# Scan result and gate with channels on partitions, the mean taken off behind the output projection

## Chip, cores and metric

One Trainium2 chip, all 8 cores. Each core runs the same program on its own batch element (256 rows of 128 values); there is no traffic between cores. The metric is the device time in microseconds of the slowest core.

## The reference

Three blocks in series on x of 8 x 256 x 128, with residuals and layer norms around them. Only the first, a Mamba-like block, is touched:

```python
xz = hidden_states @ in_proj_w.T ; x, z = split(xz, 2)      # 256 channels each
x = silu(causal_conv4(x) + conv_b)
dt = softplus(x @ dt_w.T + dt_b)                             # 4 heads
Bm, Cm = x @ B_w.T, x @ C_w.T                                # per head, 64 states
# per head, over time:
h = exp(-exp(A_log) * dt) * h + dt * B_t * x_t
y_t = h . C_t + D * x_t
y = (y - mean(y)) * rsqrt(var(y) + 1e-5) * ln_w + ln_b       # over 256 channels
output = (y * silu(z)) @ out_proj_w.T
```

Behind it come a mixture of 9 feed-forward units (one shared, eight experts with two picked per row), a latent attention with 16 heads, and the same mixture again. The feed-forward weights are multiplied in f32 split into a high and a low part.

## The kernel before

All engines' programs are written out by hand, with semaphores between them. A core's 256 rows are two tiles (C = 2) of P = 128 rows. T = 256; DI = 256 channels are KI = 2 groups of 128; there are NH = 4 heads of HP = 64 channels. PSUM is one tensor PS of 8 banks of 512 f32.

**Scan.** It is done as a masked matrix product. VectorE makes for each head the decays dec (256 + 128 columns: first tile of sources against all times, second tile against its own times) and multiplies them with B C^T into mix (`weigh`, L1243), one semaphore step s_mix a head. TensorE then has y with rows (time) on partitions: it starts banks 0 and 1 with D x (skip, L807) and adds mix^T times xdt head by head, 64 columns a matmul (`y_first`, `y_second`, L812 to L817).

**Gate and norm.** z_act = silu(z) has rows on partitions. For each tile VectorE takes statistics of y (L1255, L1257) and makes gated = (y - mean) * z_act (L1259). TensorE turns the gated rows (`turned_rows`, L845), ScalarE or VectorE copies them to SBUF (L544, L1262), and `output` (L851) multiplies them with wo_w = out_proj * ln_w. The part of ln_b needs the turned gate: `turned_gate` (L830), a copy (L540), `norm_biases` (L837) with wo_b = out_proj * ln_b. VectorE adds the bias part to X (`add_bias`, L1298) and then output times yrs = 1/sqrt(var) (`add_output`, L1303).

**Behind it.** Statistics of X (`row_stats` L1308, `row_moments` L1312), ScalarE's Ln and Exp for the root (`ln_root`, L494 and L496), xn (L1188), its transposes (L892), their high part XH (L1330) and low part XL (L1332), and the first expert matmul (L901). TensorE does in between small products of the attention's weights (L860), turns X (L726) and runs four bf16 matmuls on zeros to keep its clock (`keep_clock`, L720).

**The other engines.** SyncE's queue loads the experts' weights one after another, each load behind a wait on the front stage. ScalarE rounds the first two to their high part while the scan runs (`round_high`, L501), and GpSimd makes the low parts (`take_low`, L356) in order, part by part, and ahead of that the weight products wo_b and wo_w (L407).

Of the kernel before, what the change touches and what calls it, by code (L numbers as in the profile page):

```python
# [24 lines left out]
P = 128  # L25
# [5 lines left out]
def hybrid_kernel(nc, x, front_w, gate_in_w, mamba_w, moe_w, latent_w, low_w, w_o_t, out):  # L31
# [22 lines left out]
    with ExitStack() as ctx:  # L54
# [92 lines left out]
        z_act = sb("z_act", [P, C, DI], stack=mamba)  # L147
# [9 lines left out]
        wo_b = sb("wo_b", [P, KI, D], stack=mamba)  # L157
        z_t = sb("z_t", [P, C, DI], stack=mamba)
# [6 lines left out]
        gated = sb("gated", [P, C, DI], stack=mamba)  # L165
        g_t = sb("g_t", [P, C, DI], stack=mamba)
# [35 lines left out]
        s_z = sem("s_z"); s_zt_ps = sem("s_zt_ps"); s_zt = sem("s_zt"); s_wo = sem("s_wo");  # L202
# [7 lines left out]
        s_ob_ps = sem("s_ob_ps"); s_gated = sem("s_gated"); s_gt_ps = sem("s_gt_ps"); s_gt = sem("s_gt"); s_gt_d = sem("s_gt_d"); s_o_ps = sem("s_o_ps")  # L210
# [27 lines left out]
        def rows(c):  # L238
            return slice(c * P, (c + 1) * P)
# [66 lines left out]
        def _(sp):  # L306
# [18 lines left out]
            sp.wait_ge(s_gated, C)  # L325
# [21 lines left out]
        def _(pool):  # L347
# [138 lines left out]
        def _(act):  # L486
# [16 lines left out]
            def mamba_act():  # L503
# [14 lines left out]
                act.activation(z_act[:, :, :], PS[:, 4, :].rearrange("p (c n) -> p c n", c=C), ACT.Silu).then_inc(s_z, 1)  # L518
# [19 lines left out]
                def turned_gate(c):  # L538
                    act.wait_ge(s_zt_ps, c + 1)
                    act.copy(z_t[:, c, :], PS[:, 5 + c, 0:DI]).then_inc(s_zt, 1)  # L540
# [173 lines left out]
        def _(pe):  # L714
# [14 lines left out]
            def mamba_pe():  # L729
# [21 lines left out]
                for c in range(C):  # L751
                    first = TAPS - 1 + c * P
                    mm = pe.matmul(PS[:, 4, c * DI:(c + 1) * DI], xn_t[:, first:first + P], w_gate_s[:, :],
                                   start=True, stop=True)
# [50 lines left out]
                for c in range(C):  # L805
                    for k in range(KI):
                        pe.matmul(PS[:, c, k * P:(k + 1) * P], xs_t[:, k, rows(c)], skip_d[:, k, :], start=k == 0, stop=False)  # L807

                def y_first(h):
                    pe.wait_ge(s_mix, h + 1)  # L810
                    own = slice(h * HP, (h + 1) * HP)
                    return pe.matmul(PS[:, 0, own], mix[:, h, 0:P], xdt[:, 0, own], start=False, stop=h == NH - 1)  # L812

                def y_second(h):
                    own = slice(h * HP, (h + 1) * HP)
                    pe.matmul(PS[:, 1, own], mix[:, h, P:T], xdt[:, 0, own], start=False, stop=False)
                    return pe.matmul(PS[:, 1, own], mix[:, h, T:DEC], xdt[:, 1, own], start=False, stop=h == NH - 1)  # L817

                y_first(0)
                y_second(0)  # L820
                y_first(1)
                y_second(1)
                y_first(2)
                y_first(3).then_inc(s_y_ps, 1)
                y_second(2)
                y_second(3).then_inc(s_y_ps, 1)

                def turned_gate(c):
                    for k in range(KI):
                        mm = pe.transpose(PS[:, 5 + c, k * P:(k + 1) * P], z_act[:, c, k * P:(k + 1) * P], eye)  # L830
                    mm.then_inc(s_zt_ps, 1)

                def norm_biases(c):

                    pe.wait_ge(s_zt, c + 1)
                    for k in range(KI):
                        mm = pe.matmul(PS[:, (4, 7)[c], c * D:(c + 1) * D], z_t[:, c, k * P:(k + 1) * P], wo_b[:, k, :],  # L837
                                       start=k == 0, stop=k == KI - 1)
                    mm.then_inc(s_ob_ps, 1)


                def turned_rows(c):
                    pe.wait_ge(s_gated, c + 1)
                    for k in range(KI):
                        mm = pe.transpose(PS[:, 2 + c, k * P:(k + 1) * P], gated[:, c, k * P:(k + 1) * P], eye)  # L845
                    mm.then_inc(s_gt_ps, 1)

                def output(c):
                    pe.wait_ge((s_gt, s_gt_d)[c], 1)
                    for k in range(KI):  # L850
                        mm = pe.matmul(PS[:, 5 + c, 0:D], g_t[:, c, k * P:(k + 1) * P], wo_w[:, k, :],  # L851
                                       start=k == 0, stop=k == KI - 1)
                    mm.then_inc(s_o_ps, 1)
# [8 lines left out]

                turned_gate(0)
                turned_rows(0)
                turned_gate(1)
                pe.wait_ge(s_wo, KI)
                norm_biases(0)
                pe.wait_ge(s_wo, 2 * KI)
                turned_rows(1)
                output(0)  # L870
                norm_biases(1)
                output(1)
                attention_products()
# [304 lines left out]
        def _(dve):  # L1178
# [72 lines left out]

            def gate_rows():
                for c in range(C):
                    dve.wait_ge(s_y_ps, c + 1)
                    dve.bn_stats(yst[:, c, :], PS[:, c, 0:DI]).then_inc(s_yst, 1)  # L1255
                    dve.wait_ge(s_yst, c + 1)
                    dve.bn_aggr(ymv[:, c, :], yst[:, c, :]).then_inc(s_ymv, 1)  # L1257
                    dve.wait_ge(s_ymv, c + 1)
                    dve.scalar_tensor_tensor(gated[:, c, :], PS[:, c, 0:DI], ymv[:, c, 0:1], z_act[:, c, :],  # L1259
                                             ALU.subtract, ALU.mult).then_inc(s_gated, 1)  # L1260
                dve.wait_ge(s_gt_ps, C)
                dve.tensor_copy(g_t[:, 1, :], PS[:, 3, 0:DI]).then_inc(s_gt_d, 1)  # L1262

            def mamba_dve():
# [30 lines left out]
                dve.wait_ge(s_yrs, 1)  # L1295
                def add_bias(c):
                    dve.wait_ge(s_ob_ps, c + 1)
                    dve.tensor_tensor(X[:, c, :], X[:, c, :], PS[:, (4, 7)[c], c * D:(c + 1) * D], ALU.add).then_inc(s_xb, 1)  # L1298

                def add_output(c):  # L1300
                    dve.wait_ge(s_o_ps, c + 1)
                    dve.wait_ge(s_xb, c + 1)
                    dve.scalar_tensor_tensor(X[:, c, :], PS[:, 5 + c, 0:D], yrs[:, c:c + 1], X[:, c, :],  # L1303
# [10 lines left out]
                add_bias(0)  # L1314
                add_output(0)
                add_bias(1)
# [259 lines left out]
```

## Time and profile before

| | us |
|---|---|
| median of 3 runs (lowest, highest) | 114.86 (114.67, 115.03) |
| the profiled execution, slowest core | 115.21 |
| span of its slowest core, 7 (the eight: 111.9 to 113.5) | 113.5 |
| TensorE busy | 106.6 (94%) |
| VectorE busy | 79.8 (70%) |
| ScalarE busy | 77.9 (69%) |
| GpSimd busy | 51.7 (46%) |

Times in the trace are from the span's start. An engine's busy time overlaps that of the others. TensorE's matmuls are pipelined: in a stream, the start of the next tells more than the duration of one. An f32 matmul shows as two records, a transpose as one. VectorE and ScalarE overlap consecutive instructions in the same way when the second awaits nothing.

### The profile page before, as it was taken

Reading aid. Unit: us, or ns where it says so; the run is one execution under the profiler, and the core shown is the slowest. Engines: PE = TensorE matmul, PEld = TensorE weight load, DVE = VectorE, ACT = ScalarE, POOL = GpSimd, SP = SyncE. Lnnn points to the kernel's source line nnn. Section 1 sums busy time; section 2 is a strip of 40 time slices with the busy share of each in tenths; the row PEclk is TensorE's granted clock in tenths of the full one; section 3 lists DMA queues with packets and bytes.
Section 4 is the critical chain, followed back from the end, with each engine's and each line's share of the span. In section 5 each row is a group of like instructions: output and inputs, shape, how many; then the busy total and the mean of one; then the engine's idle time right before and its main releaser. Section 6 shows DMA issues by size and latency. Waiting matters only on the chain.

```text
span 113.5 us, 2340 instructions; the slowest of 8 cores (111.9 to 113.5 us)
## 1 busy us (share of the span) xinstructions
PE 106.6 (94%) x812; PEld 89.2 (79%) x812; DVE 79.8 (70%) x225; ACT 77.9 (69%) x176; POOL 51.7 (46%) x76
## 2 busy tenths in 40 slices
PE   5999999999999999999999789999989999999990
PEld 2378689877999999999775355667469999999980
DVE  2564699776487469999756968944655895796782
ACT  2455734529899999978267875785287987767740
POOL 6388004999999988999601385460000000000000
PEclk9999999999999888999999999999999999889999
DMA  1960059972673291000000000000000003600001
GB/s 49 132 207 0 0 152 363 273 215 116 194 259 114 9 304 56 3 6 0 0 0 0 3 0 6 0 0 0 6 0 0 0 3 116 262 0 0 0 0 46
DMA packets 3083, 8.20 MB, mean 72 GB/s; under 512 B 608, under 2 KB 1280, under 8 KB 3072
## 3 DMA queue, kind: packets, MB, share of 16 engines
q1 hardware_dynamic: 2768, 7.86, 22.7%
q10 hardware_dynamic: 304, 0.20, 0.9%
q8 instruction: 6, 0.10, 0.3%
q14 instruction: 5, 0.04, 0.1%
HBM read 7.91 MB, written 0.15 MB: 71 GB/s over the span
## 4 chain that ended last, share of the span: by engine, by line
PE 82%; DVE 6%; ACT 6%; issue 2%; DVEq 1%; POOL 1%; ACTq 0%; POOLq 0%
PE PS L901 8%; PE PS L935 8%; PE PS L906 8%; PE PS L720 8%; PE PS L902 8%; PE PS L937 8%; PE PS L936 8%; PE PS L1100 3%; PE PS L1081 2%; PE PS L996 2%; PE PS L748 2%; PE PS L1071 2%; PE PS L1046 1%; PE PS L769 1%; ACT L489 1%
## 5 line engine op out<-in xcount | busy, mean ns | idle before, releaser
L1338 DVE TENSOR_TENSOR h_lo<-PS,h_hi 128x512 fp32r<-128x512 f32 x34 | 23.1, 685 | 9.8 <-ACT PS L571 9.5
L356 POOL TENSOR_TENSOR w_lo<-raw,w_hi 128x512 fp32r<-128x512 f32 x18 | 22.9, 1288 | 8.9 <-ACT w_hi L501 8.3
L570 ACT ACTIVATE h_hi<-PS 128x512 fp32r<-128x512 f32 (+1 forms) x38 | 22.3, 586 | 5.4 <-PE PS L906 5.3
L901 PE MATMUL PS<-XH,w_hi 128*128 128x256 f32 x72 | 20.9, 291 | 0.4 <-DVE XH L1330 0.4
L935 PE MATMUL PS<-h_hi,w_hi 128*128 128x256 f32 x72 | 20.7, 288 | 0.0
L571 ACT ACTIVATE PS<-PS 128x512 f32<-128x512 f32 x34 | 20.7, 609 | 0.0
L906 PE MATMUL PS<-XL,w_hi 128*128 128x256 f32 x72 | 20.7, 288 | 0.0
L937 PE MATMUL PS<-h_lo,w_hi 128*128 128x256 f32 x72 | 20.5, 285 | 0.0
L936 PE MATMUL PS<-h_hi,w_lo 128*128 128x256 f32 x72 | 20.5, 285 | 0.0
L902 PE MATMUL PS<-XH,w_lo 128*128 128x256 f32 x72 | 20.5, 285 | 0.0
L901 PEld LDWEIGHTS PS<-XH,w_hi 128*128 128x128 f32 x72 | 14.1, 196 | 0.6 <-DVE XH L1330 0.6
L935 PEld LDWEIGHTS PS<-h_hi,w_hi 128*128 128x128 f32 x72 | 14.1, 195 | 0.2
L902 PEld LDWEIGHTS PS<-XH,w_lo 128*128 128x128 f32 x72 | 14.1, 196 | 0.0
L906 PEld LDWEIGHTS PS<-XL,w_hi 128*128 128x128 f32 x72 | 14.1, 196 | 0.0
L937 PEld LDWEIGHTS PS<-h_lo,w_hi 128*128 128x128 f32 x72 | 14.1, 195 | 0.0
L936 PEld LDWEIGHTS PS<-h_hi,w_lo 128*128 128x128 f32 x72 | 14.1, 195 | 0.0
L720 PE MATMUL PS<-still 128*128 128x512 bf16 (+1 forms) x43 | 12.8, 438 | 1.3 <-DVE still L1265 1.3
L720 PEld LDWEIGHTS PS<-still 128*128 128x128 bf16 x43 | 4.4, 109 | 6.0 <-issue 2.2
L501 ACT CAST w_hi<-raw 128x512 fp32r<-128x512 f32 x12 | 7.4, 631 | 1.8 <-DMA raw<-moe_w 1.8
L1394 DVE TENSOR_TENSOR acc<-acc,gy 128x256 f32<-128x256 f32 x14 | 7.4, 526 | 0.1
L1389 DVE TENSOR_TENSOR gy<-gates_b,PS 128x256 f32<-128x256 f32 x14 | 5.8, 414 | 1.7 <-DMA gates_b<-gates_d 0.9
L456 POOL TENSOR_SCALAR_AFFINE_SELECT probs<-probs 128x512 f32<-128x512 f32 x6 | 3.8, 635 | 3.9 <-ACT probs L697 2.3
(238 smaller groups left out, 203.0 us busy)
## 6 DMA issues: line engine op xcount, KB each, us to landing
raw<-moe_w SPq DMA_DIRECT2D x9, 512.0 KB, 4.6
gates_b<-gates_d SPq DMA_DIRECT2D x2, 768.0 KB, 5.7
mamba_s<-mamba_w SPq DMA_DIRECT2D x1, 662.0 KB, 5.8
gates_b<-gates_d SPq DMA_DIRECT2D x2, 256.0 KB, 4.2
w_gate_s<-gate_in_w SPq DMA_DIRECT2D x1, 128.0 KB, 4.4
front_s<-front_w SPq DMA_DIRECT2D x1, 67.0 KB, 3.2
front_s<-front_w ACTq DMA_DIRECT2D x1, 67.0 KB, 3.7
X<-x SPq DMA_DIRECT2D x1, 64.0 KB, 2.1
```

The costliest lines, as they stand in the source:

```text
L356: pool.tensor_tensor(w_lo[:, k, part, :], raw[:, k, part, :], w_hi[:, k, part, :].bitcast(F32), ALU.subtract).then_inc(s_w_lo, 1)
L501: act.copy(w_hi[:, k, part, :], raw[:, k, part, :]).then_inc(s_hi_a, 1)
L570: act.activation(h_hi[:, n % RING, cols], PS[:, n % RING, cols], ACT.Silu)
L571: act.activation(whole(n, cols), PS[:, n % RING, cols], ACT.Silu).then_inc(m_hi[m], 1)
L720: pe.matmul(PS[:, bank, 0:cols], still[:, 0:P], still[:, 0:cols], start=True, stop=True)
L901: pe.matmul(o, hi, XH[:, :], start=True, stop=False)
L902: pe.matmul(o, lo, XH[:, :], start=False, stop=False)
L906: return pe.matmul(o, hi, XL[:, :], start=False, stop=True)
L935: pe.matmul(o, hi, a_hi, start=h == 0 and i == 0, stop=False)
L936: pe.matmul(o, lo, a_hi, start=False, stop=False)
L937: mm = pe.matmul(o, hi, a_lo, start=False, stop=h == 1 and i == 1)
L1338: dve.tensor_tensor(h_lo[:, n % RING, cols], whole(n, cols), h_hi[:, n % RING, cols].bitcast(F32), ALU.subtract).then_inc(m_lo[m], 1)
```

## The change

z_act, y and gated have channels on partitions (KI groups of 128, by 256 times). The gate projection takes the weights as stationary and x as moving operand. The scan takes xdt of a head as stationary operand and mix as moving one; the two heads of a channel group write to partitions 0 to 63 and 64 to 127 of one bank. Gating is y * z_act with no mean taken off, and gated is at once the stationary operand of the output projection. The mean is over partitions now, so y is copied to SBUF by ScalarE and turned back by TensorE for bn_stats alone.

Since (y - m) g W = y g W - m (g W), a new product `gate_alone` has g times the weights -out_proj*ln_w and out_proj*ln_b side by side (wo_z, 256 columns): the second half is the bias part, the first is multiplied with the mean (`mean_part`) and added to the output (`less_mean`). GpSimd makes 6 weight products instead of 4, ScalarE does round_high(1, 1) after the two copies of y instead of before them, and both tiles' gating must be done before the first output.

```diff
@@ ScalarE
-                for k in range(EARLY):
-                    for part in range(2):
-                        round_high(k, part)
-                turned_gate(0)
-                act.wait_ge(s_gt_ps, 1)
-                act.copy(g_t[:, 0, :], PS[:, 2, 0:DI]).then_inc(s_gt, 1)
-                turned_gate(1)
+                def scanned(k):
+                    act.wait_ge(s_y_ps, k + 1)
+                    act.copy(y_t[:, k, :], PS[:, k, 0:T]).then_inc(s_yc, 1)
+                round_high(0, 0)
+                round_high(0, 1)
+                round_high(1, 0)
+                for k in range(KI):
+                    scanned(k)
+                round_high(1, 1)
@@ GpSimd
-                for t, by in ((wo_b, ln_bs_s), (wo_w, ln_ws_s)):
-                    for k in range(KI):
-                        pool.tensor_scalar(t[:, k, :], w_out_s[:, k, :], by[:, k:k + 1], None, ALU.mult).then_inc(s_wo, 1)
+                for k in range(KI):
+                    pool.tensor_scalar(wo_z[:, k, 0, :], w_out_s[:, k, :], ln_ws_s[:, k:k + 1], -1.0, ALU.mult,
+                                       ALU.mult).then_inc(s_wo, 1)
+                    pool.tensor_scalar(wo_z[:, k, 1, :], w_out_s[:, k, :], ln_bs_s[:, k:k + 1], None, ALU.mult).then_inc(s_wo, 1)
+                for k in range(KI):
+                    pool.tensor_scalar(wo_w[:, k, :], w_out_s[:, k, :], ln_ws_s[:, k:k + 1], None, ALU.mult).then_inc(s_wo, 1)
@@ TensorE
-                for c in range(C):
+                for k in range(KI):
+                    pe.matmul(PS[:, k, 0:T], skip_d[:, k, :], xs_t[:, k, :], start=True, stop=False)
+                def gate_alone(c, k):
+                    mm = pe.matmul(PS[:, 4 + c, 0:2 * D], z_act[:, k, rows(c)], wo_z[:, k, :, :].rearrange("p a n -> p (a n)"),
+                                   start=k == 0, stop=k == KI - 1)
+                    if k == KI - 1:
+                        mm.then_inc(s_ob_ps, 1)
+                def scan_rows(k):
+                    pe.wait_ge(s_mix, 2 * (k + 1))
+                    for i in range(2):
+                        own = slice((2 * k + i) * HP, (2 * k + i + 1) * HP)
+                        pe.matmul(PS[lanes[i], k, 0:T], xdt[:, 0, own], mix[:, 2 * k + i, 0:T], start=False, stop=False)
+                    for i in range(2):
+                        own = slice((2 * k + i) * HP, (2 * k + i + 1) * HP)
+                        mm = pe.matmul(PS[lanes[i], k, P:T], xdt[:, 1, own], mix[:, 2 * k + i, T:DEC], start=False, stop=True)
+                    mm.then_inc(s_y_ps, 1)
+                def turned_scan(k):
+                    pe.wait_ge(s_yc, k + 1)
+                    for c in range(C):
+                        mm = pe.transpose(PS[:, 2 + c, k * P:(k + 1) * P], y_t[:, k, rows(c)], eye)
+                        if k == KI - 1:
+                            mm.then_inc(s_yr_ps, 1)
+                def output(c):
                     for k in range(KI):
+                        mm = pe.matmul(PS[:, 6 + c, 0:D], gated[:, k, rows(c)], wo_w[:, k, :], start=k == 0, stop=k == KI - 1)
                     mm.then_inc(s_o_ps, 1)
...
+                pe.wait_ge(s_mix, 1)
+                pe.wait_ge(s_wo, 2 * KI)
+                gate_alone(0, 0)
+                gate_alone(0, 1)
+                scan_rows(0)
+                scan_rows(1)
+                turned_scan(0)
+                gate_alone(1, 0)
+                turned_scan(1)
+                gate_alone(1, 1)
+                pe.wait_ge(s_gated, KI)
+                pe.wait_ge(s_wo, 3 * KI)
+                output(0)
                 output(1)
+                pe.wait_ge(s_yst, C)
                 attention_products()
@@ VectorE
             def gate_rows():
+                def gate(k):
+                    dve.wait_ge(s_yc, k + 1)
+                    dve.tensor_tensor(gated[:, k, :], PS[:, k, 0:T], z_act[:, k, :], ALU.mult).then_inc(s_gated, 1)
+                gate(0)
+                add_bias(0)
+                gate(1)
                 for c in range(C):
+                    dve.wait_ge(s_yr_ps, c + 1)
+                    dve.bn_stats(yst[:, c, :], PS[:, 2 + c, 0:DI]).then_inc(s_yst, 1)
+                for c in range(C):
                     dve.wait_ge(s_yst, c + 1)
                     dve.bn_aggr(ymv[:, c, :], yst[:, c, :]).then_inc(s_ymv, 1)
+                    if c == 0:
+                        add_bias(1)
...
+                def mean_part(c):
+                    dve.wait_ge(s_ymv, c + 1)
+                    dve.tensor_scalar(y_mean[:, c, :], PS[:, 4 + c, 0:D], ymv[:, c, 0:1], None, ALU.mult).then_inc(s_mean, 1)
+                def less_mean(c):
+                    dve.wait_ge(s_mean, c + 1)
+                    dve.wait_ge(s_o_ps, c + 1)
+                    dve.tensor_tensor(PS[:, 6 + c, D:2 * D], y_mean[:, c, :], PS[:, 6 + c, 0:D], ALU.add).then_inc(s_less, 1)
...
-                add_bias(0)
+                mean_part(0)
+                mean_part(1)
+                less_mean(0)
+                less_mean(1)
+                dve.wait_ge(s_yrs, 1)
                 add_output(0)
-                add_bias(1)
+                add_output(1)
                 row_stats(0)
-                add_output(1)
+                row_stats(1)
                 row_moments(0)
-                row_stats(1)
                 row_moments(1)
```

SyncE's queue waits for s_gated of KI instead of C ahead of expert 5.

## Rows read from the trace of the kernel before

**Rows 1.** Spans and clocks: core, us from first to last instruction, mean granted clock
```profile
core 7: 113.5 us, clock 0.977
```

**Rows 2.** Waits of TensorE, 12 to 60 us: us in total, times, longest
```profile
PE PS L776 <- ACT dt_AB L527: 0.3, 1, 0.3
```

**Rows 3.** Chain of waits, 15 to 27 us: start us, us, what
```profile
15.43 0.86 PE PS L769 x4
...
19.06 0.22 PE PS L816 x2
...
20.66 0.44 DVE yst L1255
...
22.32 0.22 PE PS L830 x2
...
24.35 0.45 PE PS L851 x4
24.80 0.52 PE PS L860 x8
...
25.83 0.97 PE PS L720 x4
```

**Rows 4.** Timeline of VectorE: start us, us, line, out<-in, shapes, count
```profile
18.66 1.46 DVE L1243 TENSOR_TENSOR mix<-dec,PS 128x384 f32<-128x384 f32 x3
...
21.74 0.42 DVE L1255 BATCH_NORM_STATS2 yst<-PS 128x6 f32<-128x256 f32 x1
...
24.48 0.28 DVE L1298 TENSOR_TENSOR X<-X,PS 128x128 f32<-128x128 f32 x1
...
24.88 0.34 DVE L1303 SCALAR_TENSOR_TENSOR X<-PS,yrs,X 128x128 f32<-128x128 f32 x1
25.13 0.17 DVE L1312 BATCH_NORM_AGGREGATE ln_mv<-ln_st 128x2 f32<-128x6 f32 x1
...
25.58 0.18 DVE L1312 BATCH_NORM_AGGREGATE ln_mv<-ln_st 128x2 f32<-128x6 f32 x1
...
25.91 0.68 DVE L1188 SCALAR_TENSOR_TENSOR xn<-X,ln_mv,PS 128x128 f32<-128x128 f32 x2
```

**Rows 5.** Timeline of TensorE (L801 lies between L799 and L807)
```profile
16.98 0.60 PE L799 MATMUL PS<-c_t,b_t 64*128 64x256 f32 x4
...
17.73 1.16 PE L807 MATMUL PS<-skip_d,xs_t 128*128 128x128 f32 x8
...
26.64 0.38 PE L892 MATMUL PS<-ident,xn 128*128 128x128 f32 x2
...
27.51 0.39 PE L901 MATMUL PS<-XH,w_hi 128*128 128x256 f32 x1
```

**Rows 6.** Chain of waits, attention: eight matmuls on column strips of 32
```profile
73.12 0.79 PE PS L1100 x16
```

**Rows 7.** Timeline of ScalarE, 19 to 27 us
```profile
19.63 1.14 ACT L501 CAST w_hi<-raw 128x512 fp32r<-128x512 f32 x2 [0.51 <-DMA raw<-moe_w]
...
22.62 0.38 ACT L540 COPY z_t<-PS 128x256 f32<-128x256 f32 x1
...
25.47 0.20 ACT L494 ACTIVATE ln_lg<-ln_mv 128x1 f32<-128x1 f32 x1
...
26.03 0.17 ACT L496 ACTIVATE PS<-ln_lg 128x1 f32<-128x1 f32 x1
```

**Rows 8.** Costliest groups, whole span: busy us, mean ns of one
```profile
L1389 DVE TENSOR_TENSOR gy<-gates_b,PS 128x256 f32<-128x256 f32 x14 | 5.8, 414 | 1.7 <-DMA gates_b<-gates_d 0.9
```

**Rows 9.** Timeline of GpSimd, 9 to 24 us; in brackets idle time before
```profile
9.83 1.18 POOL L407 TENSOR_SCALAR wo_w<-mamba_s 128x128 f32<-128x128 f32 x2
18.68 4.97 POOL L356 TENSOR_TENSOR w_lo<-raw,w_hi 128x512 fp32r<-128x512 f32 x4 [7.67 <-ACT w_hi L501]
```

**Rows 10.** Stretches of core 7: busy us of each engine, clock, DMA share, GB/s
```profile
36.00:40.00 4.00, 4.00 (x33) 4.00 (x33) 1.95 (x4) 4.00 (x9) 4.00 (x4) 0.86 0.20 16
...
64.00:66.00 2.00, 1.35 (x9) 0.91 (x9) 1.76 (x4) 1.93 (x7) 1.40 (x4) 1.00 0.01 4
```

More of the change, by code:

```diff
@@ L164, in hybrid_kernel @@
         yrs = sb("yrs", [P, C], stack=mamba)
-        gated = sb("gated", [P, C, DI], stack=mamba)
-        g_t = sb("g_t", [P, C, DI], stack=mamba)
+        gated = sb("gated", [P, KI, T], stack=mamba)
         mamba.close()
@@ L750, in mamba_pe @@
                 pe.wait_ge(s_gw, 16)
-                for c in range(C):
-                    first = TAPS - 1 + c * P
-                    mm = pe.matmul(PS[:, 4, c * DI:(c + 1) * DI], xn_t[:, first:first + P], w_gate_s[:, :],
+                for k in range(KI):
+                    mm = pe.matmul(PS[:, 4, k * T:(k + 1) * T], w_gate_s[:, k * P:(k + 1) * P], xn_t[:, TAPS - 1:],
                                    start=True, stop=True)
@@ L804, in mamba_pe @@
                 pe.wait_ge(s_skip, KI)
-                for c in range(C):
-                    for k in range(KI):
[L807 to L852, printed above, removed]
+                for k in range(KI):
+                    pe.matmul(PS[:, k, 0:T], skip_d[:, k, :], xs_t[:, k, :], start=True, stop=False)
[4 more added lines that the diff above has]
+                        mm.then_inc(s_ob_ps, 1)
@@ L1250, in decays, with add_bias @@
                     weigh(h)
+            def add_bias(c):
+                dve.wait_ge(s_ob_ps, c + 1)
+                dve.tensor_tensor(X[:, c, :], X[:, c, :], PS[:, 4 + c, D:2 * D], ALU.add).then_inc(s_xb, 1)
             def gate_rows():
+                def gate(k):
[4 more added lines that the diff above has]
+                gate(1)
                 for c in range(C):
-                    dve.wait_ge(s_y_ps, c + 1)
-                    dve.bn_stats(yst[:, c, :], PS[:, c, 0:DI]).then_inc(s_yst, 1)
+                    dve.wait_ge(s_yr_ps, c + 1)
+                    dve.bn_stats(yst[:, c, :], PS[:, 2 + c, 0:DI]).then_inc(s_yst, 1)
+                for c in range(C):
                     dve.wait_ge(s_yst, c + 1)
                     dve.bn_aggr(ymv[:, c, :], yst[:, c, :]).then_inc(s_ymv, 1)
[L1258 to L1262, printed above, removed]
+                    if c == 0:
+                        add_bias(1)
             def mamba_dve():
@@ L1293, in mamba_dve @@
                 gate_rows()
[L1295 to L1298, printed above, removed]
+                def mean_part(c):
[5 more added lines that the diff above has]
+                    dve.tensor_tensor(PS[:, 6 + c, D:2 * D], y_mean[:, c, :], PS[:, 6 + c, 0:D], ALU.add).then_inc(s_less, 1)
                 def add_output(c):
-                    dve.wait_ge(s_o_ps, c + 1)
+                    dve.wait_ge(s_less, c + 1)
                     dve.wait_ge(s_xb, c + 1)
-                    dve.scalar_tensor_tensor(X[:, c, :], PS[:, 5 + c, 0:D], yrs[:, c:c + 1], X[:, c, :],
+                    dve.scalar_tensor_tensor(X[:, c, :], PS[:, 6 + c, D:2 * D], yrs[:, c:c + 1], X[:, c, :],
                                              ALU.mult, ALU.add).then_inc(s_x1, 1)
```

25 lines of the change are left out of this document (8 added, 17 removed).

## The prediction, made before the changed kernel was run

> **What bounds the kernel now.** I read the span and clock of the cores first: the slowest core is 7, and the profiled execution took 115.21 us for its span of 113.5, so 1.71 us lie around the span [rows 1]. It is 0.35 us above the median of 114.86; I work out a difference in this trace and take it off the median. Then the waits of TensorE (PE). From 12 to 60 us it waited once for anything that a name could be put to, 0.3 us [rows 2]. So PE sets the pace of the whole front and of the first expert stage, and every microsecond by which the first expert matmul (L901) starts earlier should arrive at the end.
>
> The chain of waits between 15 and 27 us says what PE does until then [rows 3]. It is PE work all through, but for one hand-over: VectorE's statistics of y at 20.66, their aggregate, the gating, and back to PE (meanwhile PE has y of the second tile and the turned gate to do, so it is hardly idle). Behind the gating stands a row of small PE jobs: turning the gated rows, biases, output, products for the attention, turning X, and four fillers that keep the clock (0.97 us).
>
> The timelines give both sides of that stretch. On VectorE the last weighting of the decays (mix) ends at 18.66 + 1.46 = 20.12; the last addition to X starts at 24.88; the moments end at 25.76, the second xn at 25.91 + 0.68 = 26.59 [rows 4]. On PE the first expert matmul starts at 27.51 [rows 5]. The stretch that the change touches is thus 20.12 to 27.51 us, 7.39 us.
>
> **The change on PE.** In a stream of f32 matmuls one of 256 columns costs 0.43 us (0.86 for 2), one of 128 columns 0.22 (0.45 for 2), a transpose 0.11 (0.22 for 2) [rows 3]. The twelve scan matmuls of 64 columns each cost as much as those of 128: L812, L816 and L817 follow one another at 0.22 a call. Before, skip (4 calls) and scan (12) hold PE from 17.73 to about 17.73 + 1.16 + 12 x 0.22 = 21.5 [rows 5]. After:
> - skip is 2 calls of 256 columns: 17.73 + 0.86 = 18.6.
> - gate_alone(0, both k), new here, 2 x 0.43: to 19.45. It stands in a hole: scan_rows(1) can't start before mix ends at 20.12 anyway. (All four gate_alone calls, 1.72, replace the turned gates and the biases, 0.44 + 0.88.)
> - scan_rows(k): two heads on separate halves of the columns of the array, 256 then 128 columns. One behind the other that is 2 x 0.43 + 2 x 0.22 = 1.30 us; side by side 0.65. The trace of before has no halves of columns, so I bound it. Two halves of the rows of the array (L799, L801, the same lengths) take 17.73 - 16.98 = 0.75 us for the four [rows 5], and four column strips of 32 in the attention stage take 0.79 for eight matmuls (four of 256, four of 128 columns) that would be 2.6 in turn [rows 6]. I take 0.76, by the row nearest in kind; ends 0.65 and 1.30.
>
> The Trainium skill, "TensorEngine Tiling (Array Packing)", Key Properties, says that changing the tiling mode drains TensorE. The row of L799 and L801 agrees as far as it goes: 0.75 us for work of 0.65, so some 0.1 us lost. By the rule each of the new switches (into the scan, out of it) could cost a whole pipeline tail, which I estimate at 0.16 us from the two transposes of xn (0.38 us for a stream of 0.22); the gain below would then be about 0.1 us smaller.
>
> With a switch of 0.1, scan_rows(0) starts at 19.55, its result is there at 20.4, that of scan_rows(1) at 21.05 (before: y of the second tile at about 21.5). From there PE is no longer the bound: turned_scan(0) 20.95, gate_alone(1,0) to 21.6, turned_scan(1) with its first result at 21.9, gate_alone(1,1) to 22.25, the two outputs (0.45 each) to 23.15, the attention's products to 23.65. PE then waits for X.
>
> **The change on ScalarE and VectorE.** ScalarE copies y to SBUF instead of z and g, a copy of 128x256 is 0.38 us; scanned(0) runs 20.45 to 20.8, scanned(1) 21.1 to 21.45. The cast that is moved behind them, round_high(1,1), used to run in the second half of the 1.14 us from 19.63; it now runs 21.45 to 22.05 [rows 7]. VectorE then, with hand-overs of 0.03 to 0.05 us (xn ends at 26.59 and its transposes start at 26.64 [rows 4, 5]):
> - gate(0) 20.85 to 21.25 (a product of that width from PSUM: 0.41 [rows 8]), add_bias(0) 21.2, gate(1) 21.5 to 21.9.
> - bn_stats of the turned y 21.95 to 22.35 and to 22.7 (0.42 each, started 0.35 apart), aggregates 0.18 and add_bias(1) 0.28 between them: to 23.1.
> - mean_part twice, less_mean twice, 128x128 each, 0.28 us, 0.2 apart where nothing is awaited: 23.0 to 23.9. Four instructions that before has not, some 0.8 us, all on the path now.
> - add_output(1) at 24.05 (before 24.88). Its yrs is ready at 23.55, as ScalarE's Ln and Exp take 0.2 each from 23.1.
> - Statistics of both, then moments of both: the second moment ends at 25.0 (before 25.76), but the first, which before was the earlier by far, comes at 24.87, against 25.13 + 0.17. ScalarE's four roots lasted from 25.47 to 26.20 [rows 7] and now start at 24.9 instead and end at 25.63; second xn ends at 26.0 instead of 26.59, 0.57 earlier.
> - PE gets X 0.82 earlier, so the fillers end at about 25.8 and don't hold back the transposes of xn any more. These wait for xn, L901 at 26.72 instead of 27.51, 0.79 earlier.
>
> The gain is thus between 0.57 (as of xn) and 0.79 (as of L901), where each overlap of VectorE instructions that I took from before may be lost. I take 0.65 us.
>
> **What costs nothing, and under what cover.** GpSimd has two weight products more, 2 x 0.59 us; it was idle for 7.67 us before 18.68, ended the old ones at 11.0, and PE asks for the first four at 18.6. w_hi(1,1) comes 1.3 us later (22.05), and GpSimd reaches it after three w_lo of about 1.24 us, at 22.4: cover 0.35 us. Is it gone, w_lo comes as much later, and the first to want it is down(2), in the expert stage, for which it now lies ready at 18.68 + 4.97 = 23.65, four microseconds before even L901 [rows 9]. The gate projection keeps two calls of 256 columns. SP's wait on gated now ends at 21.9 instead of 22.9, so expert 5 loads earlier; its first reader comes well into the expert stage.
>
> **The rivals.**
> - *VectorE's chain eats it.* After 20.85 there are 18 VectorE instructions up to the second moment, many on a semaphore of the one before. With 0.04 us more at each than I counted, the gain is gone; with the same at a few, it is 0.1 to 0.3. For it: before, PE was the bound here, so VectorE's slack hid such costs. Against: the 0.03 to 0.05 hand-overs are measured. At 0.1 gained: 114.75.
> - *The gain is absorbed later.* ScalarE is busy 4.00 of 4 us from 36 to 40, as PE is [rows 10]; if it rather than PE set the pace, a start 0.65 earlier would shift nothing. Against: it begins when PE's first group is done, so it shifts too. 114.85.
> - *Slower: the halves of columns run one after the other.* Then the result of scan_rows(1) comes at 19.55 + 2.6 + 0.2 = 22.3 instead of 21.05, all behind it moves by 1.25, and the kernel is 0.6 slower: 115.45. It decides from 1.09 us a group on. The strips at 0.79 for eight speak against it.
> - *The clock falls.* PE now has a gap of some 0.8 us before X and one of 0.2 before xn. A fall to 1.2 GHz would double the fillers and the start of the experts, some 2 us of work: about 115.5. In the attention stage PE was busy 1.35 of 2.00 us and kept a granted clock of 1.00 [rows 10], which speaks against it.
>
> **How the numbers follow.** Forecast (0.35 to 1.0 us gained) 0.58; VectorE's chain 0.22, of which 0.04 to the slow side; absorbed 0.06; columns in turn 0.07; clock 0.07. 114.86 - 0.65 = 114.2 us. What can be told from no change is 0.3%, 0.34 us. Faster 0.58, same 0.18 + 0.06 = 0.24, slower 0.04 + 0.07 + 0.07 = 0.18. Range: the low end is the larger bound 0.79 with scan_rows at 0.65 instead of 0.76 (0.1 for each of two), 1.0: 113.85. The high end takes in the eaten gain and a little over, 115.1; the two slow cases and what is below are left out, about 0.18. The forecast's own range is 113.85 to 114.5.
>
> **What would show it.** Scan matmuls of one k starting in pairs and 0.75 to 0.8 us a group; scanned(1) ending 1.3 us after mix; VectorE without PE in its chain from 22.7 on; an idle PE of 0.5 to 1 us ahead of turning X; the second xn 0.5 to 0.6 and the first L901 0.6 to 0.8 earlier than mix's end would put them before (7.39 us from mix's end to L901, now 6.6 to 6.8); fillers ended before xn is ready; no new waits of PE behind L901. I am wrong if the groups take over 1 us, if VectorE's instructions from gate(0) to the last addition take over 4 us, or if the clock of the stretch from 24 to 28 us isn't 1.00.

## The result and the profile after

The changed kernel takes 114.28 us (median of 7 runs, 114.21 to 114.65). The kernel before, run beside it, takes 114.69 (median of 7, 114.58 to 115.03). The ratio is 0.9961, 95% interval 0.9948 to 0.9974: 0.45 us faster by the ratio (0.41 between the medians), where 0.65 was forecast. The profiled execution took 114.21 us. In some executions the cores of one die have a lower granted clock and take longer; the ratios of this document leave those out, the medians don't. The clock isn't what made the changed kernel faster: 17 later executions of the kernel before, with no core's mean under 0.994, have a median of 114.84 us.

These are lines of the changed kernel's page, for core 4:

```profile
span 112.5 us, 2309 instructions; the slowest of 8 cores (111.4 to 112.5 us)
PE 103.6 (92%) x791; PEld 85.5 (76%) x796; DVE 79.5 (71%) x228; ACT 77.8 (69%) x175; POOL 52.5 (47%) x78
```

PE's busy time fell by 3.0 us and the kernel's time by 0.45. Not all of the 3.0 is the change's (core 6 of the same execution, with the same span, shows 104.6 busy), and the span doesn't measure it either: core 7 of the profiled execution before [rows 1] had a lower granted clock in one stretch. The stretch from 38 to 46 us on cores 7 and 0 of the kernel before (length, then us busy of PE, its weight loads, VectorE, ScalarE and GpSimd, then clock, DMA share, GB/s):

```profile
38.00:46.00 8.00, 8.00 (x62) 8.00 (x61) 5.72 (x9) 8.00 (x17) 7.23 (x6) 0.81 0.47 132
```
```profile
38.00:46.00 8.00, 7.41 (x64) 7.21 (x63) 5.95 (x10) 8.00 (x17) 6.93 (x7) 1.00 0.36 132
```

So I measure the change by a distance that doesn't depend on where a core stood: from the start of the last group of three mix instructions to the start of the first expert matmul, called the front below. Before it is 27.51 - 18.66 = 8.85 us [rows 4, 5], and within 0.01 the same on all eight cores. Here is VectorE after (core 6; start us, us, line, output and inputs, count, idle time before):

```profile
18.85 1.45 DVE L1232 TENSOR_TENSOR mix<-dec,PS 128x384 f32<-128x384 f32 x3
21.16 0.42 DVE L1248 TENSOR_TENSOR gated<-PS,z_act 128x256 f32<-128x256 f32 x1 [0.86 <-ACT y_t L540]
21.50 0.28 DVE L1243 TENSOR_TENSOR X<-X,PS 128x128 f32<-128x128 f32 x1
21.81 0.42 DVE L1248 TENSOR_TENSOR gated<-PS,z_act 128x256 f32<-128x256 f32 x1
22.31 0.76 DVE L1255 BATCH_NORM_STATS2 yst<-PS 128x6 f32<-128x256 f32 x2
...
23.24 0.17 DVE L1258 BATCH_NORM_AGGREGATE ymv<-yst 128x2 f32<-128x6 f32 x1
23.33 0.58 DVE L1295 TENSOR_SCALAR y_mean<-PS,ymv 128x128 f32<-128x128 f32 x2
23.83 0.48 DVE L1301 TENSOR_TENSOR PS<-y_mean,PS 128x128 f32<-128x128 f32 x2
24.22 0.60 DVE L1306 SCALAR_TENSOR_TENSOR X<-PS,yrs,X 128x128 f32<-128x128 f32 x2
...
25.77 0.68 DVE L1177 SCALAR_TENSOR_TENSOR xn<-X,ln_mv,PS 128x128 f32<-128x128 f32 x2 [0.30 <-ACT PS L499]
```

And PE on the same core:

```profile
18.88 1.03 PE L811 MATMUL PS<-wo_z,z_act 128*128 128x256 f32 x4
19.84 0.65 PE L821 MATMUL PS<-mix,xdt 128*64 128x256 f32 x4
20.32 0.39 PE L824 MATMUL PS<-mix,xdt 128*64 128x128 f32 x4
20.54 0.60 PE L821 MATMUL PS<-mix,xdt 128*64 128x256 f32 x4
...
24.88 0.44 PE L728 MATMUL PS<-ident,X 128*128 128x128 f32 x2 [0.66 <-DVE X L1306]
25.38 1.04 PE L722 MATMUL PS<-still 128*128 128x512 bf16 x4
26.25 0.58 PE L881 MATMUL PS<-ident,xn 128*128 128x128 f32 x2
26.76 0.40 PE L872 MATMUL PS<-small,rep 8*128 8x32 f32 x2
...
27.32 0.38 PE L890 MATMUL PS<-XH,w_hi 128*128 128x256 f32 x1
```

The front is 27.32 - 18.85 = 8.47 us, 0.38 less than before, again within 0.01 on all cores. The first scan group takes 20.54 - 19.84 = 0.70 us with both heads side by side. The last addition to X starts about 5.6 us after the mix group (6.2 before [rows 4]). PE's waits from 12 to 60 us were one of 0.3 before [rows 2]; after, on core 6, they are (us in total, times, longest):

```profile
PE PS L728 <- DVE X L1306: 0.7, 1, 0.7
PE PS L924 <- DVE h_lo L1344: 0.6, 1, 0.6
PE PS L777 <- ACT dt_AB L530: 0.3, 1, 0.3
```

The chain of waits of the changed kernel, core 6 (start us, us, what), has VectorE alone from the statistics of y to the last addition to X, where the kernel before had PE with the outputs and the attention's products [rows 3]:

```profile
22.31 0.76 DVE yst L1255 x2
...
23.57 0.20 DVE y_mean L1295
...
24.48 0.35 DVE X L1306
...
24.88 0.44 PE PS L728 x2
```

The first wait is PE idling ahead of X, as forecast (0.5 to 1). The second isn't the change's, although the kernel before showed none on core 7. Its core 0, at full clock, has the same:

```profile
PE PS L935 <- DVE h_lo L1338: 0.6, 1, 0.6
```

### The profile page after: what moved, and what is told of

Its sections match the earlier page's. It is cut to its first block, busy times and chain, and to the rows that moved or that the text cites. A ratio compares the mean times of both kernels' runs of the same rounds, so it can differ in the third digit from the quotient of the medians.

```text
span 112.5 us, 2309 instructions; the slowest of 8 cores (111.4 to 112.5 us)
## 1 busy us (share of the span) xinstructions
PE 103.6 (92%) x791; PEld 85.5 (76%) x796; DVE 79.5 (71%) x228; ACT 77.8 (69%) x175; POOL 52.5 (47%) x78
## 4 chain that ended last, share of the span: by engine, by line
PE 66%; DMA 11%; DVE 9%; ACT 6%; issue 3%; DVEq 1%; POOL 1%; ACTq 1%; POOLq 0%
PE PS L924 7%; PE PS L890 6%; PE PS L926 6%; PE PS L925 6%; PE PS L895 6%; PE PS L891 6%; DMA front_s<-front_w 4%; DMA gates_b<-gates_d 4%; PE PS L722 4%; PE PS L1089 3%; DMA gates_d<-gates_t 2%; PE PS L1070 2%; PE PS L985 2%; PE PS L750 2%; PE PS L1060 2%
## 5 line engine op out<-in xcount | busy, mean ns | idle before, releaser
L890 PE MATMUL PS<-XH,w_hi 128*128 128x256 f32 x72 | 20.4, 285 | 0.4 <-DVE XH L1336 0.4
L895 PE MATMUL PS<-XL,w_hi 128*128 128x256 f32 x72 | 20.2, 281 | 0.0
L924 PEld LDWEIGHTS PS<-h_hi,w_hi 128*128 128x128 f32 x72 | 13.5, 188 | 0.9 <-DVE h_lo L1344 0.6
L890 PEld LDWEIGHTS PS<-XH,w_hi 128*128 128x128 f32 x72 | 13.5, 188 | 0.6 <-DVE XH L1336 0.6
L895 PEld LDWEIGHTS PS<-XL,w_hi 128*128 128x128 f32 x72 | 13.5, 188 | 0.0
L891 PEld LDWEIGHTS PS<-XH,w_lo 128*128 128x128 f32 x72 | 13.5, 188 | 0.0
L925 PEld LDWEIGHTS PS<-h_hi,w_lo 128*128 128x128 f32 x72 | 13.5, 188 | 0.0
L926 PEld LDWEIGHTS PS<-h_lo,w_hi 128*128 128x128 f32 x72 | 13.5, 188 | 0.0
L722 PE MATMUL PS<-still 128*128 128x512 bf16 (+1 forms) x40 | 11.7, 428 | 1.5 <-DVE still L1263 1.3
```

Source lines behind the costliest of these rows:

```text
L722: pe.matmul(PS[:, bank, 0:cols], still[:, 0:P], still[:, 0:cols], start=True, stop=True)
L890: pe.matmul(o, hi, XH[:, :], start=True, stop=False)
L891: pe.matmul(o, lo, XH[:, :], start=False, stop=False)
L895: return pe.matmul(o, hi, XL[:, :], start=False, stop=True)
L924: pe.matmul(o, hi, a_hi, start=h == 0 and i == 0, stop=False)
L925: pe.matmul(o, lo, a_hi, start=False, stop=False)
```

## The experiments

In all of them, "front" is the distance from the mix group to the first expert matmul, 8.85 before and 8.47 after. From there to the end of the span the cores at full clock took 85.1 to 85.4 us in the median of every kernel, in no order that follows the front (single cores 84.3 to 85.8).

**Both heads on one half of the columns.**

```diff
-  pe.matmul(PS[lanes[i], k, 0:T], xdt[:, 0, own], mix[:, 2 * k + i, 0:T], ...)
+  pe.matmul(PS[lanes[0], k, 0:T], xdt[:, 0, own], mix[:, 2 * k + i, 0:T], ...)
```

The second head's product over the first 128 sources goes to the partitions of the first head; the count of matmuls and columns is the same.

> The changed kernel, but the matmuls of 256 columns of both heads of a group go to the same half of the array's columns (partitions 0 to 63), so that they run in turn; the 128-column pair stays as it is. Left wrong by it: the odd heads' part from the first tile of sources is added to the even heads. Theory (the halves run side by side, and the scan's second group is on the path): a group goes from 0.67 us to about 1.1, two groups are 0.85 later, and with nothing to cover it the time is 0.85 above the changed kernel's 114.28, 115.1. Rival (the scan is under the cover of VectorE or the halves never overlapped): groups as long as before, 114.3.

Measured: 115.32 us, ratio to before 1.0043 (1.0028 to 1.0058), front 9.33, 0.86 more than the change. PE, core 4:

```profile
19.91 0.86 PE L821 MATMUL PS<-mix,xdt 128*64 128x256 f32 x3
...
21.04 0.81 PE L821 MATMUL PS<-mix,xdt 128*64 128x256 f32 x3
```

A group now takes 1.13 us instead of 0.70, and twice the difference is the whole loss. The halves do work side by side, and without that the change is a loss: at 1.13 us a group it is slower than before. The prediction had this rival decide from 1.09 us on. With a gain of 0.38 instead of 0.65, two groups may lose only 0.19 each, and the balance lies at about 0.89 (an estimate, 0.70 + 0.19).

**Without the mean.** mean_part and less_mean are left out, so the mean of y is not taken off.

```diff
-                mean_part(0)
-                mean_part(1)
-                less_mean(0)
-                less_mean(1)
@@ add_output
-                    dve.wait_ge(s_less, c + 1)
-                    dve.scalar_tensor_tensor(X[:, c, :], PS[:, 6 + c, D:2 * D], yrs...
+                    dve.wait_ge(s_o_ps, c + 1)
+                    dve.scalar_tensor_tensor(X[:, c, :], PS[:, 6 + c, 0:D], yrs...
```

> The changed kernel without mean_part and less_mean: the mean isn't taken off, and the four VectorE instructions (about 0.9 us from 23.33 to 24.22) are gone. Theory A (VectorE's chain is the bound, but the root yrs, ready at 23.89, is right behind it): the additions start at 23.93 instead of 24.22, so 0.3 us less, 114.0. Rival B (the whole of the four is on the path): 0.8 to 0.9 less, 113.45. Rival C (PE bounds this stretch): no change, 114.3.

Measured: 114.07 us, ratio 0.9924 (0.9900 to 0.9948), front 8.17, 0.30 less. On core 6:

```profile
22.93 0.18 DVE L1258 BATCH_NORM_AGGREGATE ymv<-yst 128x2 f32<-128x6 f32 x1
23.61 0.61 DVE L1306 SCALAR_TENSOR_TENSOR X<-PS,yrs,X 128x128 f32<-128x128 f32 x2 [0.51 <-ACT yrs L551]
```

Four instructions of 1.0 us together give back only 0.30, because ScalarE's yrs is late next. VectorE's chain sets the front, and part of the price of these four lies beside ScalarE's two functions for the root: without the four, VectorE waits 0.51 us for the root.

**The mean in one instruction a tile.** ScalarE copies PS[:, 4 + c, 0:D] to SBUF, VectorE then does mean times that plus output in one instruction, and add_bias(1) goes behind the two.

```diff
+                    act.copy(y_mean[:, c, :], PS[:, 4 + c, 0:D]).then_inc(s_mean, 1)
@@ VectorE
-                    dve.tensor_tensor(PS[:, 6 + c, D:2 * D], y_mean[:, c, :], PS[:, 6 + c, 0:D], ALU.add)...
+                    dve.scalar_tensor_tensor(PS[:, 6 + c, D:2 * D], y_mean[:, c, :], ymv[:, c, 0:1], PS[:, 6 + c, 0:D], ALU.mult, ALU.add)...
@@
-                mean_part(0)
-                mean_part(1)
                 less_mean(0)
                 less_mean(1)
+                add_bias(1)
```

> The changed kernel with the gate's product with the weights copied to SBUF by ScalarE in its idle stretch (22.3 to 23.4), so that one scalar_tensor_tensor per tile does what mean_part and less_mean did, and add_bias(1) behind them. Output as the reference. Theory A: two VectorE instructions of some 0.25 less and none more on the path, but add_bias(1) now lies behind the aggregates; additions at about 24.0 instead of 24.22, 0.2 us less, 114.1. Rival B (the mean's instructions are fully on the path): 0.5 less, 113.8. Rival C: PE bounds, 114.3.

Measured: 114.69 us, ratio 0.9992 (0.9976 to 1.0008), a miss. The front is 8.52 on six cores, 8.81 on core 1 and 8.76 on core 3. Two causes can be read from the trace. On every core the two instructions stand apart (core 2):

```profile
23.44 0.80 DVE L1307 SCALAR_TENSOR_TENSOR PS<-y_mean,ymv,PS 128x128 f32<-128x128 f32 x2
24.15 0.28 DVE L1250 TENSOR_TENSOR X<-X,PS 128x128 f32<-128x128 f32 x1
24.35 0.60 DVE L1313 SCALAR_TENSOR_TENSOR X<-PS,yrs,X 128x128 f32<-128x128 f32 x2
```

The pair holds 0.80 us where two that await nothing take 0.60, since the second needs output(1). add_bias(1), which lay in a hand-over before, now costs 0.2 of its own. And on core 3, on ScalarE:

```profile
20.56 0.62 ACT L504 CAST w_hi<-raw 128x512 fp32r<-128x512 f32 x1 [1.50 <-DMA raw<-moe_w]
21.08 0.67 ACT L540 COPY y_t<-PS 128x256 f32<-128x256 f32 x2
```

The weights of expert 1 landed late there; the cast that stands ahead of the copies of y waited for them, and y waited for the cast: 0.24 to 0.29 us. These explain the front. The time is 0.36 us above the change by the ratios, and that isn't all explained: the longest span of the profiled execution was core 2's, with a front of 8.52 and some 0.4 us more behind it than on the other cores, which no run looked into.

**Two spare VectorE copies, on either kernel.** Two tensor_scalar from X to a spare buffer, 128x128 each, ahead of VectorE's wait for the turned gated rows (before) and for yrs (after).

```diff
+                for c in range(C):
+                    dve.tensor_scalar(spare[:, c, :], X[:, c, :], 1.0, None, ALU.mult)
                 dve.wait_ge(s_gt_ps, C)      (in the kernel before)
                 dve.wait_ge(s_yrs, 1)        (in the changed kernel)
```

> The kernel before with two spare VectorE instructions (X copied, 128x128 each, 0.2 us apart) between the last gating and the copy of the turned rows. Theory (before the change, PE bounds this stretch and VectorE has a gap of 0.59 us here): from the last group of mix to the first expert matmul 8.85 us as before, time ratio 1.000. Rival (VectorE was the bound already): 0.4 us more, 1.0035.

> The changed kernel with the same two spare VectorE instructions, ahead of the additions of the output. Theory (the bound is now VectorE's chain): from the last group of mix to the first expert matmul 8.47 + 0.4 = 8.87 us, time as before the change, ratio 0.9995. Rival (PE still bounds): 8.47, 0.996.

Measured, before plus copies: 115.54 us, ratio 1.0063 (1.0036 to 1.0090); front 8.85 on four cores and 8.95, 9.43, 9.83 and 9.90 on cores 1, 6, 4 and 2. After plus copies: 118.2 us (118.11 to 118.37) against 114.8; front 8.82, 8.73 and 8.79 on cores 0, 3 and 5, and 9.8 to 11.1 on the others. Both missed, for the spare copies themselves stretched. Core 4 of the second kernel, VectorE and GpSimd:

```profile
23.42 1.42 DVE L1323 TENSOR_SCALAR spare<-X 128x128 f32<-128x128 f32 x2
```
```profile
23.48 1.27 POOL L357 TENSOR_TENSOR w_lo<-raw,w_hi 128x512 fp32r<-128x512 f32 x1
```

The copies end when GpSimd's instruction does (24.84 and 24.75). On core 0 of the first kernel the two took 0.39. The stretching turns out to be useful, since the pair has another length on each core. Before the change, 0.39 to 0.76 us cost nothing (four cores at 8.85), and 0.87, 1.35, 1.75 and 1.83 cost 0.10, 0.58, 0.98 and 1.05: each time the length less 0.77. After it, 0.35, 0.40, 0.43 and 1.42 (core 6) cost 0.26, 0.32, 0.35 and 1.33: the length less 0.08 or 0.09. So VectorE had 0.77 us to spare at the one place, and has less than 0.1 at the other. The remaining four cores of the second kernel lost their clock as well, which the last section tells.

**Two spare matmuls of the clock-keeping kind, on either kernel.** keep_clock(2, 0) ahead of attention_products.

```diff
                 output(1)
                 pe.wait_ge(s_yst, C)         (in the changed kernel only)
+                keep_clock(2, 0)
                 attention_products()
```

> The kernel before with two more filler matmuls on PE (bf16, 512 columns, 0.22 us each) between the last output projection and the attention's products. Theory (PE bounds): the additions to X follow the output directly and only their later turning is held up; PE's work behind is 0.43 longer, so 8.85 + 0.4 = 9.25 us from mix to the first expert matmul, ratio 1.0035. Rival (VectorE and ScalarE bound it): 8.85, 1.000.

> The changed kernel with the same two filler matmuls ahead of the attention's products. Theory: PE waits there for X for 0.66 us, which covers 0.43: 8.47 us from mix to the first expert matmul, ratio 0.996. Rival (PE bounds): 8.9, 1.000.

Measured: before plus two 115.23 us, ratio 1.0033 (1.0004 to 1.0061), front 9.25, that is +0.40. After plus two 114.43, ratio to before 0.9976 (0.9958 to 0.9994), front 8.47 on seven cores, that is nothing; core 7 had 8.70, by a late load as in the third experiment. The idle time of PE ahead of X fell from 0.66 to 0.22 us, by what the two matmuls take. At this place PE's work is on the path before the change, and after it isn't.

**The spare copies again, read from PSUM.** For this pair and the three runs that follow, the chip granted all kernels, the one before included, a lower clock later in the span (mean 0.95 to 0.99), so their times stand 2 us higher. The front was at 1.00, but for two cores named below, and its distance carries the verdict.

```diff
-                    dve.tensor_scalar(spare[:, c, :], X[:, c, :], 1.0, None, ALU.mult)
+                    dve.tensor_scalar(spare[:, c, :], PS[:, c, 0:D], 1.0, None, ALU.mult)
```

> As e4, but the two spare VectorE instructions read PSUM and write SBUF, so that they have no two SBUF sides. Theory (PE bounds before the change; the long spare instructions of e4 came from GpSimd's work on SBUF): 0.3 to 0.4 us for the two on all eight cores, hidden by the gap of 0.59; 8.85 us from mix to the first expert matmul on all cores, ratio 1.000. Rival: cores with stretched spare instructions again, 1.003 or more.

> As e5, with the two spare instructions reading PSUM. Theory (VectorE's chain bounds after the change): 8.47 + 0.4 to 0.5 = 8.9 us on all cores, PE idle 1.1 us ahead of turning X, ratio 1.000. Rival 1 (PE bounds): 8.47, 0.996. Rival 2: an idle PE of 1.1 us already costs its clock, as 1.34 did on one core of e5; then some core shows a granted clock near 0.5 behind it and the ratio is over 1.01.

Measured: 117.14 and 117.37 us against 116.91 for the kernel before. Front 8.85 on all eight cores of the first kernel; 8.87 on five of the second, 9.27 on core 1, where the casts waited 2.59 us for a load and held up the copies of y, and 9.35 and 9.41 on cores 5 and 6, where the granted clock fell to 0.50 ahead of the first expert matmul (last section). The last additions to X stand as on the other cores there. The pair takes 0.48 us on every core of both, GpSimd or not. It costs nothing before and 0.40 after. Core 0 of the second kernel:

```profile
23.84 0.48 DVE L1323 TENSOR_SCALAR spare<-PS 128x128 f32<-128x128 f32 x2
```

What the two pairs of experiments show together: before the change PE's work counts and VectorE has slack, after it PE has slack and VectorE's work counts. So the bound of this stretch went from PE to VectorE. The spare instructions of VectorE don't stand at the same place in both kernels, though: before, they lie in a gap of its waiting for PE, ahead of the additions, and after, directly ahead of the additions. No run put them directly ahead of the additions in the kernel before.

**The cast of the second expert behind the copies of y.**

```diff
-                round_high(1, 0)
                 for k in range(KI):
                     scanned(k)
+                round_high(1, 0)
                 round_high(1, 1)
```

> The changed kernel with round_high(1, 0) too behind ScalarE's two copies of y. Theory (on a core on which expert 1 lands late, that cast holds up the copies, as on two cores of e3 and one of e7, 0.2 to 0.3 us; GpSimd has 3 us and more to spare for its w_lo): 8.47 on all cores, late loads included, ratio 0.995 to 0.996, no worse than the change. Rival (GpSimd's chain, now about 1 us later, holds PE in the expert stage): PE waits for w_lo, 1.000 or more.

Measured: 116.92 us against 116.91, front 8.47 on all eight cores. It costs nothing; that it helps with a late load wasn't seen, as no load was late in that trace.

**The mean in one instruction, add_bias(1) between the two, casts behind.** The third experiment and the last one together, with this order:

```diff
                 less_mean(0)
+                add_bias(1)
                 less_mean(1)
-                add_bias(1)
```

> e3 and e10 together, with add_bias(1) between the two instructions that take the mean off, where e3's second one waited for PE's second output. Theory: add_output starts 0.15 to 0.2 us earlier than in the changed kernel, 8.3 us from mix to the first expert matmul, ratio 0.994. Rival (PE's output is what the additions wait for): 8.45 to 8.5, 0.996.

> The kernel of e11 once more, as the chip of that call ran all kernels, the one before too, at a lower clock, so that no ratio came out. In the profile of e11 the first expert matmul stands 8.33 us behind mix, against 8.47 in the changed kernel and 8.85 before. Theory (PE passes the whole of it on to the end): 0.5 us less than before, ratio 0.995 to 0.9955, a little better than the changed kernel's 0.996. Rival (the gain beyond the changed kernel's is absorbed in the expert stage): 0.9965.

Both runs are the same kernel. The front is 8.33 on all cores in both, 0.14 less than the change. On core 0:

```profile
23.01 0.35 DVE L1307 SCALAR_TENSOR_TENSOR PS<-y_mean,ymv,PS 128x128 f32<-128x128 f32 x1
23.27 0.28 DVE L1250 TENSOR_TENSOR X<-X,PS 128x128 f32<-128x128 f32 x1
23.47 0.35 DVE L1307 SCALAR_TENSOR_TENSOR PS<-y_mean,ymv,PS 128x128 f32<-128x128 f32 x1
23.73 0.60 DVE L1313 SCALAR_TENSOR_TENSOR X<-PS,yrs,X 128x128 f32<-128x128 f32 x2
```

add_bias(1) now fills the wait for output(1). Times: 116.72 us against 116.91, and in five rounds 116.7 against 117.04, ratio 0.9972 (0.9942 to 1.0002). The interval holds both no change against the kernel before and the change's own 0.9961, so whether the 0.14 arrives at the end is open.

## Why the prediction was right, and by how much it was off

The mechanism was right, and the sign. The size was not: 0.45 us were gained where the sum gave 0.65. That the measured 114.28 us stands so near to the forecast 114.2 is in part luck, as the kernel before took 114.69 beside it, and not the 114.86 from which the forecast was taken off. The term of the sum that was mis-sized is the stretch after the scan: VectorE's chain, and what PE does between xn and the first expert matmul. Offsets in us from the start of the mix group, predicted and measured on core 6:

| | predicted | measured |
|---|---|---|
| scan_rows(0) starts | 0.89 | 0.99 |
| gate(1) starts | 2.84 | 2.96 |
| bn_stats starts | 3.29 | 3.46 |
| last aggregate ends | 4.44 | 4.56 |
| less_mean ends | 5.24 | 5.46 |
| PE turns X | 5.79 | 6.03 |
| second xn ends | 7.36 | 7.60 |
| first expert matmul | 8.06 | 8.47 |

- *PE's part.* A group takes 0.70 us, forecast 0.76, between the bounds. The scan starts 0.10 later than forecast, since skip, the first full-array work behind the row halves of L799, holds PE for 0.97 instead of 0.86 (before it was 0.99 for work of 0.89, 17.73 to 18.72, so this loss isn't new); gate_alone takes 0.96 for 0.86, which is the 0.1 that was counted. By their places both are changes of tiling, but no run took one away, so that this is the cause isn't shown. The Trainium skill, "TensorEngine Tiling (Array Packing)", Key Properties, says that a change of tiling mode drains TensorE; by that rule, the trace agrees, at 0.1 a switch and not at the 0.16 that I had estimated.
- *VectorE's chain.* Another 0.05 at the hand-over to bn_stats, which the aggregates give back, and 0.1 at mean_part and less_mean (0.58 for a pair that was taken at 0.48). bn_stats doesn't wait for VectorE's own gating but for PE's turned y: y_t of the second group is there at 21.41 + 0.37 = 21.78, and PE turns it at 22.00, behind gate_alone(1, 0), which began at 21.57. No run put that product behind the turning. The gain at the second xn is 7.93 - 7.60 = 0.33 instead of 0.57. The rival that VectorE's chain eats the gain thus points the right way, but with 0.24 lost it didn't come down to the 0.1 to 0.3 that this rival had left in its small form.
- *Behind xn.* The first expert matmul was forecast 0.70 after the end of xn, and it is 0.87 (0.92 before). The forecast had it that the fillers held back the transposes, and gave 0.22 for their going. But before, the transposes started at 26.64 and the second xn ended at 26.59 [rows 5, 4]: the fillers held them by 0.05, and 0.05 is what came. From the first small product to L890 PE takes 27.32 - 26.76 = 0.56 us in both kernels. That is PE work after a hand-over, which a sooner xn shifts but does not shorten. The gain at L901 of 0.79 was therefore never there; that at xn, 0.57, with this 0.05, was the upper end. 0.24 and 0.17 together are the 0.41 by which the front is longer than 8.06; the forecast had taken 0.14 of that off already (0.65 for 0.79).
- *Fillers.* They were forecast ended before xn is ready. They end at 26.25 and the first xn at about 26.1, so they held the first transpose by about 0.1, the second by nothing.
- *Covers.* They held. w_hi(1,1) ran 21.68 to 22.30, forecast 21.45 to 22.05, and GpSimd went through its four w_lo without a gap:

```profile
18.81 4.97 POOL L356 TENSOR_TENSOR w_lo<-raw,w_hi 128x512 fp32r<-128x512 f32 x4 [6.88 <-ACT w_hi L504]
```

What the prediction did not see is the other cast, round_high(1, 0), which stays ahead of the copies and hangs on a load. Before, no copy of that early moment was on the path. When the load is late the changed kernel loses 0.23 to 0.40 us on that core. In the traces of the change and of the six runs that keep this order it was late on 4 of 56 cores (1 and 3 in one run, 7 and 1 in two others), in that of the change itself on none.

- *Absorbed later.* No: the stretch from the first expert matmul to the end is as long in all kernels.
- *Signs.* The groups, the idle PE ahead of X and VectorE's 3.66 us from gate(0) to the last addition (under 4) came as said. scanned(1) ended 1.48 us after mix instead of 1.3 (21.78 - 20.30), and the first expert matmul stands 7.02 us behind mix's end (27.32 - 20.30), where 6.6 to 6.8 was forecast and 7.39 was before.
- *No new waits behind L901.* Right, but read from a core whose PE ran at 0.81 from 38 us on. There it was slow enough never to wait for h_lo. On core 0 the wait of 0.6 us was there before too, and not in the row that the prediction read [rows 2]. Its cause is told below.
- *The clock.* 1.00 from 24 to 28 us on all cores, as forecast, with PE busy 1.34 of 2 us at first (first number after the length). This rival's own sum doesn't come out, though: 2 us of work at half the clock on top of 114.2 would be 116.2, not 115.5. The last section shows how near the fall was.

```profile
24.00:26.00 2.00, 1.34 (x11) 0.70 (x10) 1.70 (x10) 0.82 (x6) 1.92 (x3) 1.00 0.74 250
```

The 0.45 us of the ratio and the 0.38 of the front agree within the uncertainty (0.30 to 0.60 by the interval).

## What to carry to other kernels

Before a bound moves off an engine, list the chain of the engine that takes over, hand-over by hand-over, and follow it to the instruction that counts; fixed work behind the last hand-over shifts but doesn't shrink, so the gain is the smaller of the two. Test which engine holds a stretch by adding a spare instruction to each engine in turn, with operands in PSUM, and measure the distance between two instructions, not the span. A spare instruction of several lengths tells more than one: it shows the slack itself, as the length from which on it costs. Read waits from a core at full clock, look at the clock of every core before a longer distance is put down to work, and put nothing that hangs on a load ahead of an instruction that has come onto the path.

## What the runs showed of the hardware

- **VectorE is held up by GpSimd on SBUF.** Two 128x128 copies from SBUF to SBUF took 0.35 to 0.43 us alone and up to 1.83 when they met GpSimd's w_lo; from PSUM they took 0.48 on every core. The accumulation of VectorE, with two SBUF inputs, takes 0.41 us elsewhere and 1.54 beside w_lo. In the changed kernel (core 6) VectorE and GpSimd show:

```profile
43.16 1.54 DVE L1400 TENSOR_TENSOR acc<-acc,gy 128x256 f32<-128x256 f32 x1
```
```profile
43.12 1.29 POOL L356 TENSOR_TENSOR w_lo<-raw,w_hi 128x512 fp32r<-128x512 f32 x1 [0.22 <-ACT w_hi L504]
```

The Trainium skill, "SBUF — State Buffer", Who interferes with whom, says that a VectorE copy that takes both port pairs, or one with two SBUF inputs, and a GpSimd instruction that reads SBUF block each other wholly. The traces agree for VectorE's side, as the copies ended 0.09 us behind GpSimd's instruction (24.84 and 24.75); GpSimd's own kept its 1.26 to 1.31 us, and took 1.34 where the copies had begun first (core 3). PE's wait of 0.6 us for h_lo in both kernels ends 1 us behind such a collision, with VectorE busy without a gap in between; that it is the cause is read from this order, and no run took the collision away.

- **A pause of PE can cost the clock, and the changed kernel is near to it.** PE idles once ahead of turning X. In the changed kernel that is 0.66 us, and with 0.22 to 0.71 us in its variants no core of any trace lost its clock there. The spare copies made the pause longer:

| idle ahead of X | cores whose clock fell to 0.50, the 1.2 GHz level | cores that kept 1.00 |
|---|---|---|
| 0.92 to 1.00 us (copies from SBUF) | none | 0, 3, 5 |
| 1.05 us (copies from PSUM) | 5, 6 | 0, 1, 2, 3, 4, 7 |
| 1.34 us (copies from SBUF) | 2 | none |
| 1.99 us (copies from SBUF) | 1, 4, 7 | 6 |

So the same pause on the same program costs the clock on some cores and not on others, and what decides it isn't shown. Cores 5 and 0 of the run with copies from PSUM (the pause of core 5, then for each the stretches as above):

```profile
24.93 0.44 PE L729 MATMUL PS<-ident,X 128*128 128x128 f32 x2 [1.05 <-DVE X L1307]
```
```profile
26.00:28.00 2.00, 2.00 (x10) 1.35 (x7) 1.51 (x5) 1.52 (x4) 1.92 (x3) 0.67 0.00 0
28.00:30.00 2.00, 2.00 (x10) 2.00 (x11) 0.00 (x0) 0.76 (x4) 1.92 (x3) 0.50 0.82 221
```
```profile
26.00:28.00 2.00, 2.00 (x13) 1.46 (x12) 1.47 (x5) 1.97 (x6) 1.92 (x3) 1.00 0.01 4
```

Core 4 of the run with copies from SBUF:

```profile
25.41 0.47 PE L729 MATMUL PS<-ident,X 128*128 128x128 f32 x2 [1.99 <-DVE X L1307]
```
```profile
26.00:28.00 2.00, 2.00 (x7) 0.84 (x6) 0.68 (x3) 1.91 (x6) 1.92 (x3) 0.50 0.00 0
```

So the rival "the clock falls" was a real one: 0.4 us more of idle time than the changed kernel has was enough on two of eight cores. Its price, from the mix group to the end of the span, was about 2.5 us on those two (0.5 of the front and 2.0 behind it, against cores 4 and 7). With copies from SBUF it was 1.0 and 1.2 us on cores 1 and 7 and 3.2 on core 4, against core 6 with the same pause and no fall. Of the 3.4 us by which that kernel was slower than the kernel before, the clock is thus the greater part, and the stretched copies the rest.
